# Layer 0's opening: loads split and reordered, query projection ahead of key and value, query parts placed by two transfers

## The diff under test

- The weight of the queries is laid out by tiles of 128 columns, and within a tile by dimension first and head second. The first two token tiles get one load and one semaphore each; the key/value weight comes with the first query tile's weight, the three others with the tokens of batch 1. The tokens of batches 2 and 3 are loaded after the first two query tiles were placed, and the load of `wo` stands between those two tiles.
- The first query tile is projected ahead of key and value. Of batch 0, only query tiles 0 and 1 are finished ahead of the loop; 2 and 3 are finished in its first steps, as in the other batches.
- The norm of batch 1 moves up between the projections; the bias row is made in step 1, and the wait of TensorE for it goes to the first matmul that reads it.
- The DRAM buffer holds the parts outermost, and `place_q` reads it back with one transfer of 6 x 16 partitions, whose source repeats parts 0 and 1 three times, and one of 16, where there were seven of 16 partitions.

```diff
     bf_raw = sb("bf_raw", [P, ER, D], F32)
-    wq_raw, wq = weight("wq0", [P, KD, D])
+    wq_raw, wq = weight("wq0", [P, JT, KD, P])
     wkv_raw, wkv = weight("wkv0", [P, KD, K2 + HD0])
...
-    x_in = [sem(f"x_in{n}") for n in ("_first", "_rest")]
-    wq_in, kv_in, wo_in, wf_in, small_in = sems("wq_in kv_in wo_in wf_in small_in")
+    x_in = [sem(f"x_in_{n}") for n in ("tile0", "tile1", "rest")]
+    kv_q0_in, q_x1_in, wo_in, wf_in, small_in = sems("kv_q0_in q_x1_in wo_in wf_in small_in")
     w_hi, qkv_lo, out_lo = sems("w0_hi qkv0_lo out0_lo")
...
     def sync(sp):
...
         rows = dram["x"].rearrange("(n p) d -> p n d", p=P)
-        sp.dma_start(X[:, 0:BT, :], rows[:, 0:BT, :]).then_inc(x_in[0], 16)
-        sp.dma_start(wkv_raw[:, :, :], dram["wkv0"]).then_inc(kv_in, 16)
-        sp.dma_start(wq_raw[:, :, :], tiled("wq0")).then_inc(wq_in, 16)
-        for b in range(1, NB):
-            sp.dma_start(X[:, b * BT:(b + 1) * BT, :], rows[:, b * BT:(b + 1) * BT, :]).then_inc(x_in[1], 16)
+        for t in range(BT):
+            sp.dma_start(xrow(0, t), rows[:, t, :]).then_inc(x_in[t], 16)
+        sp.dma_start(wkv_raw[:, :, :], dram["wkv0"]).then_inc(kv_q0_in, 16)
+        sp.dma_start(wq_raw[:, 0, :, :], dram["wq0"][0]).then_inc(kv_q0_in, 16)
+        sp.dma_start(wq_raw[:, 1:JT, :, :], dram["wq0"][1:JT].rearrange("j p k n -> p j k n")).then_inc(q_x1_in, 16)
+        sp.dma_start(X[:, BT:2 * BT, :], rows[:, BT:2 * BT, :]).then_inc(q_x1_in, 16)
         sp.dma_start(wf_raw[:, :, :], tiled("wf0")).then_inc(wf_in, 16)
...
         sp.dma_start(bf_raw[:, :, :], tiled("bf0")).then_inc(wf_in, 16)
+        send_q(sp, 0, 0)
+        place_q(sp, 0, 0)
         sp.dma_start(wo_raw[:, :, :], tiled("wo0")).then_inc(wo_in, 16)
-        for j in range(JT):
-            send_q(sp, 0, j)
-            place_q(sp, 0, j)
+        send_q(sp, 0, 1)
+        place_q(sp, 0, 1)
+        for b in range(2, NB):
+            sp.dma_start(X[:, b * BT:(b + 1) * BT, :], rows[:, b * BT:(b + 1) * BT, :]).then_inc(x_in[2], 16)
         for i in range(END):
...
                 place_q(sp, b + 1, 1)
-            if 1 <= b < NB and s == 1:
+            if within(b) and s == 1:
                 send_q(sp, b, 2)
-            if 1 <= b < NB and s == 2:
+            if within(b) and s == 2:
                 send_q(sp, b, 3)
                 place_q(sp, b, 2)
-            if 1 <= b < NB and s == 5:
+            if within(b) and s == 5:
                 place_q(sp, b, 3)
...
     def send_q(sp, b, j):
...
         if b:
-            sp.wait_ge(q_in[j], 16 * len(Q_PARTS) * b)
-        sp.dma_start(bounce[j], q_stage[j % 2][:, :, :]).then_inc(q_sent[j % 2], 16)
+            sp.wait_ge(q_in[j], 32 * b)
+        sp.dma_start(bounce[j].rearrange("s p q -> p s q"), q_stage[j % 2][:, :, :]).then_inc(q_sent[j % 2], 16)
...
     def place_q(sp, b, j):
...
             sp.wait_ge(st_b, PAIRS * (b - 1) + PPJ * (j + 1))
-        parts = bounce[j].rearrange("(h d) s q -> s d h q", d=HD0)
-        for slot, part in enumerate(Q_PARTS):
-            sp.dma_start(q_aug[slot * HD0:(slot + 1) * HD0, 8 * j:8 * j + 8, :], parts[part]).then_inc(q_in[j], 16)
+        rows = bounce[j].rearrange("s (d h) q -> (s d) (h q)", d=HD0).rearrange("(a r) n -> a r n", a=1)
+        heads = slice(8 * j, 8 * j + 8)
+        sp.dma_start(q_aug[0:6 * HD0, heads, :], rows[:, 0:2 * HD0, :].to_broadcast([3, 2 * HD0, 8 * TB])).then_inc(q_in[j], 16)
+        sp.dma_start(q_aug[6 * HD0:ROWS, heads, :], rows[0, 2 * HD0:3 * HD0, :]).then_inc(q_in[j], 16)
...
     def place_max(sp, g):
...
             ln1.inverse(pl, t, minus_half)
-        for j in range(JT):
-            pool_q_lo(pl, 0, j)
-        pool_v(pl, 0)
+        pool_q_lo(pl, 0, 0)
         for t in range(BT):
             ln1.inverse(pl, BT + t, minus_half)
+        pool_q_lo(pl, 0, 1)
+        pool_v(pl, 0)
         for i in range(END):
...
             pool_q_lo(pl, b + 1, s - 10)
-        if 1 <= b < NB and s in (0, 1):
+        if within(b) and s in (0, 1):
             pool_q_lo(pl, b, 2 + s)
...
     def scalar(act):
         sync_consts(act)
-        act.wait_ge(kv_in, 16)
+        act.wait_ge(kv_q0_in, 32)
         act.activation(wkv[0][:, :, :], wkv_raw[:, :, :], ACT.Copy).then_inc(w_hi, 1)
-        act.wait_ge(wq_in, 16)
-        for j in range(JT):
-            act.activation(wq[0][:, :, j * P:(j + 1) * P], wq_raw[:, :, j * P:(j + 1) * P], ACT.Copy).then_inc(w_hi, 1)
+        act_wq(act, 0)
         for t in range(BT):
             act_xT(act, 0, t, t)
+        act_wq(act, 1)
+        act_q(act, 0, 0)
+        act_wq(act, 2)
+        act_q_mid(act, 0, 0)
+        act_wq(act, 3)
         act_kv(act, 0, 2)
         act_k_mid(act, 0)
-        for j in range(JT):
-            act_q(act, 0, j)
-            act_q_mid(act, 0, j)
+        act_q(act, 0, 1)
+        act_q_mid(act, 0, 1)
         act.wait_ge(small_in, 144)
...
         act.activation(bias_hi[:, :], bias_raw[:, :], ACT.Copy).then_inc(rows_made, 1)
+        act_q(act, 0, 2)
         for i in range(END):
             act_step(act, i)
+
+    def act_wq(act, j):
+        if j:
+            act.wait_ge(q_x1_in, 32)
+        act.activation(wq[0][:, j, :, :], wq_raw[:, j, :, :], ACT.Copy).then_inc(w_hi, 1)
...
     def act_xT(act, b, t, bank):
...
             act_q(act, b + 1, 2)
-        if 1 <= b < NB and s == 0:
+        if within(b) and s == 0:
             act_q(act, b, 3)
-        if 1 <= b < NB and s in (0, 1):
+        if within(b) and s in (0, 1):
             act_q_mid(act, b, 2 + s)
...
     def vector(dve):
-        dve.wait_ge(x_in[0], 16)
         for t in range(BT):
+            dve.wait_ge(x_in[t], 16)
             ln1.stats(dve, t, xrow(0, t))
             ln1.moments(dve, t)
+        ln1.apply(dve, 0, xrow(0, 0), x_tok[:, 0, :])
         lo_part(dve, wkv[0][:, :, :], wkv[1][:, :, :], wkv_raw[:, :, :], w_hi, 1, qkv_lo)
-        for t in range(BT):
-            ln1.apply(dve, t, xrow(0, t), x_tok[:, t, :])
+        ln1.apply(dve, 1, xrow(0, 1), x_tok[:, 1, :])
         dve_wq(dve, 0)
...
             dve_xT(dve, 0, t, t)
-        for j in range(1, JT):
-            dve_wq(dve, j)
+        dve_wq(dve, 1)
+        dve.wait_ge(q_x1_in, 32)
+        ln1.stats(dve, BT, xrow(1, 0))
+        ln1.moments(dve, BT)
+        dve_q(dve, 0, 0)
+        dve_wq(dve, 2)
+        dve_wq(dve, 3)
         dve_k(dve, 0, 2)
+        ln1.stats(dve, BT + 1, xrow(1, 1))
         dve_k_lo(dve, 0)
+        ln1.moments(dve, BT + 1)
+        dve_q(dve, 0, 1)
         dve_v(dve, 0)
-        for j in range(JT):
-            dve_q(dve, 0, j)
+        for t in range(BT):
+            dve_a1(dve, 1, t)
         dve.wait_ge(small_in, 144)
+        dve_q(dve, 0, 2)
+        for i in range(END):
+            dve_step(dve, i)
+
+    def dve_wq(dve, j):
+        lo_part(dve, wq[0][:, j, :, :], wq[1][:, j, :, :], wq_raw[:, j, :, :], w_hi, 1 + j + 1, qkv_lo)
+
+    def dve_bias(dve):
         dve.wait_ge(rows_made, 2)
...
                                  ALU.mult, ALU.add).then_inc(masks_made, 1)
-        dve.wait_ge(x_in[1], 16 * (NB - 1))
-        for t in range(BT):
-            ln1.stats(dve, BT + t, xrow(1, t))
-            ln1.moments(dve, BT + t)
-        for t in range(BT):
-            dve_a1(dve, 1, t)
-        for i in range(END):
-            dve_step(dve, i)
-
-    def dve_wq(dve, j):
-        cols = slice(j * P, (j + 1) * P)
-        lo_part(dve, wq[0][:, :, cols], wq[1][:, :, cols], wq_raw[:, :, cols], w_hi, 1 + j + 1, qkv_lo)
...
     def dve_a1(dve, b, t):
...
             dve_q(dve, b + 1, 2)
-        if 1 <= b < NB and s == 0:
+        if within(b) and s == 0:
             dve_q(dve, b, 3)
...
             dve_gates(dve)
+        if b == 0 and s == 1:
+            dve_bias(dve)
...
     def dve_stats(dve, b, s):
...
             t = (s - 3) // 4
+            if b == 0 and t == 0:
+                dve.wait_ge(x_in[2], 16 * (NB - 2))
             ln1.stats(dve, (b + 2) * BT + t, xrow(b + 2, t))
...
             pe_xT(pe, 0, t, t)
+        pe.wait_ge(xT_lo, BT)
+        pe_q(pe, 0, 0)
         pe.wait_ge(qkv_lo, 1)
         pe_kv(pe, 0, 2)
-        pe_q(pe, 0, 0)
+        pe_q(pe, 0, 1)
         pe_v(pe, 0)
-        for j in range(1, JT):
-            pe_q(pe, 0, j)
+        pe_q(pe, 0, 2)
+        pe_q(pe, 0, 3)
         pe.wait_ge(small_in, 144)
-        pe.wait_ge(masks_made, 1)
         pe.wait_ge(ones_made, 2)
...
         for k in range(KD):
-            last = split_product(pe, ps[6 + j % 2][:, 0:TB], (wq[0][:, k, j * P:(j + 1) * P], wq[1][:, k, j * P:(j + 1) * P]),
+            last = split_product(pe, ps[6 + j % 2][:, 0:TB], (wq[0][:, j, k, :], wq[1][:, j, k, :]),
                                  (xT[0][:, k, :], xT[1][:, k, :]), k == 0, k == KD - 1)
...
         if s % PPJ == 0 and x == 0:
-            pe.wait_ge(q_in[s // PPJ], 16 * len(Q_PARTS) * (b + 1))
+            pe.wait_ge(q_in[s // PPJ], 32 * (b + 1))
         if g >= 2:
...
```

(6 more changed lines are left out.)

## What the kernel has to compute

```python
# x: (4, 256, 512), Wq: (512, 512), Wkv: (512, 32)
x = x + LN(attn0(LN(x), Wq, Wkv, Wo))
x = x + LN(ffn0(LN(x), W, bias, A, Bf, coeffs, scales))   # 512 -> 512 with rank-16 adapters
x = x + LN(attn1(LN(x), ...))                             # 32 heads of 128, 8 key/value heads
x = x + LN(swiglu(LN(x), ...))                            # 512 -> 1376 -> 512

def attn0(h):
    q = (h @ Wq).reshape(b, s, 32, 16)
    k, v = split(h @ Wkv)
    scores = einsum('bqhd,bkd->bhqk', q, k) * 16 ** -0.5
    scores = where(causal, scores + slopes * (k_pos - q_pos), -inf)
    return einsum('bhqk,bkd->bqhd', softmax(scores), v).reshape(b, s, 512) @ Wo
```

## The kernel as it stood

| what | before |
|---|---|
| median of 3 runs | 1187.85 us (1183.77 to 1189.68) |
| the profiled execution: time, span | 1190.48 us, 1188.7 us |
| mean granted TensorE clock | 0.961 |
| TensorE busy | 1075.5 us, 90% |
| VectorE, ScalarE, GpSimd busy | 737.5, 617.4, 623.3 us |
| DMA queue of SyncE | 36240 packets, 49.27 MB |
| reads back of query parts (`q_aug<-q_bounce`) | 112, 64 KB each, 2.2 us from issue to landing |

### Profiler output for the unedited kernel

How to read it: one execution, slowest core, us unless ns; L and a number is a source line. 1 busy time by engine, 2 the same in 40 slices (tenths; PEclk the granted TensorE clock), 3 DMA queues, 4 the chain that set the end, 5 groups by cost and what they waited for, 6 DMA issues and landing times.

```text
span 1188.7 us, 22841 instructions
## 1 busy us (share of the span) xinstructions
PE 1075.5 (90%) x7400; PEld 934.9 (79%) x7400; DVE 737.5 (62%) x2271; ACT 617.4 (52%) x1463; POOL 623.3 (52%) x720
## 2 busy tenths in 40 slices
PE   4678897886799999999999999999999978999995
PEld 3366675655789999999999999999999856888884
DVE  3778787748676666565666666565665765433446
ACT  3477677743557565656666675666566531111110
POOL 1488888863536355544544463554446224544444
PEclk9698899987999999999999999999999988999998
DMA  7211202012001011001001110110000100111101
GB/s 256 61 58 36 75 25 71 17 61 96 34 4 54 1 37 54 31 4 53 35 0 53 35 53 0 35 53 13 23 0 2 53 1 29 52 54 53 53 1 71
DMA packets 36920, 50.38 MB, mean 42 GB/s; under 512 B 4835, under 2 KB 26225, under 8 KB 35827
## 3 DMA queue, kind: packets, MB, share of 16 engines
q1 hardware_dynamic: 36240, 49.27, 12.3%
q10 hardware_dynamic: 614, 0.29, 0.1%
HBM read 44.10 MB, written 5.24 MB: 42 GB/s over the span
## 4 chain that ended last, share of the span: by engine, by line
PE 66%; DVE 7%; ACT 2%; issue 2%; POOL 2%; DVEq 0%; ACTq 0%; POOLq 0%
PE bank L177 21%; PE bank L178 21%; PE bank L179 21%; PE bank L1455 3%; DVE turn_tok L1243 1%; DVE q_sum L1725 1%; DVE post_six L1225 1%; ACT prob L1624 1%; DVE XT_lo L1313 1%; POOL prob L1901 1%; PE bank L1434 1%; DVE pre_six L1225 1%; DVE acc L1243 0%; POOL q_rot L1893 0%; DVE ln_six L133 0%
## 5 line engine op out<-in xcount | busy, mean ns | idle before, releaser
L177 PE MATMUL bank<-XT_hi,w_hi 128*128 128x256 f32 x768 | 221.3, 288 | 9.2 <-DVE v_lo L1734 5.4
L179 PE MATMUL bank<-XT_hi,w_lo 128*128 128x256 f32 x768 | 217.9, 284 | 0.0
L178 PE MATMUL bank<-XT_lo,w_hi 128*128 128x256 f32 x768 | 217.7, 284 | 0.0
L177 PEld LDWEIGHTS bank<-XT_hi,w_hi 128*128 128x128 f32 x768 | 146.7, 191 | 9.8 <-DVE v_lo L1734 5.6
L1624 ACT ACTIVATE prob<-prob,neg_max 128x128 f32<-128x128 f32 (+1 forms) x256 | 113.4, 445 | 67.6 <-DVE neg_max L1744 67.6
L178 PEld LDWEIGHTS bank<-XT_lo,w_hi 128*128 128x128 f32 x768 | 146.5, 191 | 0.0
L179 PEld LDWEIGHTS bank<-XT_hi,w_lo 128*128 128x128 f32 x768 | 146.4, 191 | 0.0
L1901 POOL TENSOR_SCALAR prob<-prob,row_inv 128x128 f32<-128x128 f32 (+1 forms) x256 | 138.8, 560 | 4.2 <-DVE row_inv L1752 4.2
L1893 POOL TENSOR_TENSOR q_rot<-q_rot,sin 128x512 f32<-128x512 f32 x64 | 82.7, 1292 | 88.1 <-ACT q_rot L1591 88.1
L425 POOL TENSOR_TENSOR prob_lo<-prob,prob_hi 128x768 f16<-128x768 f32 x64 | 105.1, 1646 | 15.2 <-ACT prob_hi L576 15.2
L177 PE MATMUL bank<-wo_hi,oT_hi 128*128 128x512 f32 x256 | 107.5, 420 | 5.5 <-DVE oT_lo L1760 3.3
(11 more groups left out here) (195 smaller groups left out, 3196.0 us busy)
## 6 DMA issues: line engine op xcount, KB each, us to landing
wo_raw<-in_wo_dram SPq DMA_DIRECT2D x9, 1024.0 KB, 4.8
ffn_raw<-in_ffn_w_dram SPq DMA_DIRECT2D x11, 768.0 KB, 4.3
w_raw<-in_w_dram SPq DMA_DIRECT2D x8, 1024.0 KB, 6.0
q_aug<-q_bounce SPq DMA_DIRECT2D x112, 64.0 KB, 2.2
w_raw<-in_w_dram SPq DMA_DIRECT2D x8, 512.0 KB, 4.1
q_bounce<-q_stage SPq DMA_DIRECT2D x16, 192.0 KB, 1.9
X<-in_x_dram SPq DMA_DIRECT2D x4, 512.0 KB, 9.2
out_dram<-X SPq DMA_DIRECT2D x8, 256.0 KB, 2.0
```

The source lines that it names most:

```text
L177: pe.matmul(out, lh, rh, start=first, stop=False)
L178: pe.matmul(out, lh, rl, start=False, stop=False)
L179: return pe.matmul(out, ll, rh, start=False, stop=last)
```

## On the chip

Change in run time: +2.2%.

The change made the kernel slower: 1212.25 us (median of 4 runs, 1208.32 to 1214.93) against 1186.11 us for the kernel before beside it (median of 4 runs), a ratio of 1.0221 with a 95% interval of 1.0201 to 1.0241. I had forecast 1176 us, with 1169 to 1182 as the range. One later run of the kernel before took 2109.22 us and stands outside every ratio.

The account below looks back on a forecast made before the run. Layer 0's loop was taken as a chain without spare time at its head, TensorE nearly gapless from layer 1; 12 to 13 us, plus 0 to 1, less about 1, net 12: 1187.85 - 12 = 1175.9, expected 1176, range 1169 to 1182.

Parts of the forecast that it names:

- with two issues for seven: Opening, first query tile: sent near 17 us, it should be in place near 22 us, needing two read issues instead of seven.
- takes issue time off a queue that mostly waits; I count 0 to 1 us: Later batches: the 28 reads per batch become 8, saving issue time on a mostly waiting queue, worth 0 to 1 us.
- the wider reads land late in each batch: Rival: something else paces the loop and late reads give the lead back step by step, 1190 us; slower by over 0.5%: 0.03.
- The first projection at about 12 us, the first tile sent near 17: Opening: projection waits for two token tiles and a quarter of the weight, starting 3 us earlier; first query tile leaves near 17.
- First scores at about 23.5 us: Opening: TensorE projects all four query tiles before step 0, holding the first scores to about 23.5 us, 9 us gained.
- The first exponentials near 36 us: Opening: less stall behind first scores and query tiles 2, 3 no longer before the maxima give 3 to 4 us more.
- The sum: Whole kernel: 12 to 13 us earlier, 0 to 1 from later batches, about 1 taken back for feed-forward and output weights; net 12.
- The clock: Opening: TensorE's clock, at 0.50 from 30 to 40 us before, would perhaps be kept up; no separate size given.

## Afterwards

### Why the prediction was wrong

**The main cause.** The wide read of the query parts repeats its source three times, with the three copies as the outermost dimension, and so it runs on three of the 16 DMA engines: a DMA share of 0.19 at 61 GB/s, its packets in three streams, over 8 us for 384 KB. Before, seven reads of 64 KB took its place and that of the small one beside it; they take 3.2 us to issue and each lands 2.2 us after its issue. With the rows outermost and the copies inside, and nothing else different, the same transfer moved at over 200 GB/s, landed in 3.8 us, and the kernel took 1174.03 us for 1212.25. That kernel pairs the parts wrongly; one with three plain reads of 32 partitions in place of the wide one, which computes the reference, took 1175.53 us. The measured outcome, 26 us over before, is this loss of 38.2 us less the 11.3 us that all the rest of the change gains (1185.37 - 1174.03); the two sets of runs stand 0.7 us apart in the kernel before. The Trainium skill states this rule, in "DMA: Bandwidth & Descriptors", section "Rules for kernel authors": an outermost dimension of fewer than 16, its example being a leading broadcast of c copies, keeps a whole DMA on at most c engines. This case's trace agrees, with 3.0 engines' worth of time for three copies.

**The step that failed.** I took it that the first query tile, sent near 17 us, would be in place near 22 us, "with two issues for seven", and that in later batches the change "takes issue time off a queue that mostly waits; I count 0 to 1 us". I priced the issue and not the transfer. The issue did shrink, from 3.2 us for seven to about 1.3 for two, but the landing of the new form had no row in the trace of before, and I gave it that of a transfer of another shape and a sixth of the size. In place of the 0 to 1 us gained, the placing cost 30.7 us with the new opening held the same (1212.25 against 1181.60 us with the seven reads).

**The way to the other side.** I named as a way to a slower kernel that "the wider reads land late in each batch", with 1190 us. The direction was there, but it was reckoned as a lead given back, not as a new wait. What made it large is who stands behind the read: the maxima, which share its queue. TensorE's matmuls waited 27.9 us for them instead of 6.7 us in the first 290 us, and with the copies inside the idle time of that kind fell from 57.5 us to 3.3, counted over both of TensorE's parts. In the opening the sends waited too: ScalarE stood 11.24 us for that of the second tile, and SyncE 10.1 us (36.98 to 47.04 us) for that of the third, while the first maxima lay ready from 42.04 us on and were issued at 48.31. With the copies inside they were ready at 35.55 and issued at 36.36 us.

**The first projection at about 12 us, the first tile sent near 17.** Right: 11.80 and 16.95 us.

**First scores at about 23.5 us.** Wrong in the kernel as changed (30.48 us), right once the read is quick: 24.01 us with the copies inside.

**The first exponentials near 36 us.** Too early even with the quick read: 40.2 us. I had counted that most of the 4.27 us for which TensorE stands behind the first scores would go, since the norm of batch 1 is done by then, and that the third and fourth query tiles would no longer precede the maxima in SyncE's queue, 3 to 4 us together. The stall stayed: 3.84 us with the copies inside. VectorE takes up the fourth query tile ahead of the first maxima, ScalarE writes that tile into the buffer of the second, and it waited 4.69 us for that one's send, which had been issued behind the load of `wo`. No run moved that load, so its share is not shown. And the third tile still precedes the maxima: its placing was issued at 35.13 us and the first maxima at 36.36. So the front gained 8.4 us (48.6 - 40.2) where I had counted 12 to 13.

**The sum.** A net gain of 12 us was nevertheless about what the rest of the change brings: 11.3 us with the copies inside, 9.8 us with three plain transfers (1185.37 - 1175.53). That it fits is partly luck, as it comes in other parts than I said. The new opening with the seven reads of before is worth only 3.8 us; the other 6.1 to 7.6 us come from quick reads in fewer issues. In the opening they bring the first exponentials' scores from 44.0 to 40.2 us, or to 40.6 with plain transfers. By the last of those scores the gain over before is 13.5 us with the copies inside (250.4 - 236.9), but 8.7 us with plain transfers (250.4 - 241.7), in an execution of 1181.53 us, the slowest of its four. What the later batches give, for which I had 0 to 1 us, stays open.

**The clock.** I had hoped that TensorE's clock might be kept up in the opening. In the kernel as changed it was 0.50 from 25 to 40 us, a level of 1.2 GHz, after TensorE had stood idle from about 22.5 us on. With the copies inside it still was 0.50 from 30 to 35 us. The mean over the span fell from 0.961 to 0.946 and was 0.965 with the copies inside. I take the lower clock as a part of the 38.2 us that follows from the waits; no run separates it.

### What to carry to other kernels

A merged transfer is priced by its landing as well as its issue, and its landing is not that of the pieces. If the new form has no row in the trace, the spread over the DMA engines is the first thing to ask for: here three copies outermost cost 38.2 us against copies inside the rows, and 36.7 us against plain transfers. Then look at what shares the queue: here three transfers of 2 KB for the maxima, on which TensorE waits, stood behind 384 KB, and TensorE's waits for them grew by 21.2 us. Look also at what the issuing engine itself waits for: SyncE stood for a late send while maxima lay ready. When several parts of a change come together, run the one that touches the steady loop by itself: it paid or cost in each of the batches, while the opening pays once.

### What was not expected of the hardware

- The order of dimensions of a source with a repeat of three made the DMA share 0.19 or 0.76 for the same 96 rows of 4 KB, and the rate 61 or 209 GB/s.
- Transfers of 2 KB issued on the same queue behind such a slow read waited for its end, although at a share of 0.19 most engines had nothing to do. Six were issued from 48.31 us on, right behind a read issued at 47.04 us. Five of the eight packets of each started by 53.61 us; the other eighteen started in sixes at 54.40, 55.17 and 55.65 us, and TensorE was released at 56.97 us. Here it was enough that three of the eight packets of a small transfer stood behind the read.
